# Cross attention: one exponential over two neighbouring banks of scores instead of one per bank

### What is the reference?

```python
q = (Q @ Wq + bq) / T
k = K @ Wk + bk
v = V @ Wv + bv
# reshaped to (b, n, 16 heads, 8)
scores = jnp.einsum('bqhd,bkhd->bhqk', q, k)
attn = jax.nn.softmax(scores, axis=-1)
out = jnp.einsum('bhqk,bkhd->bqhd', attn, v).reshape(b, -1, D_MODEL)
return out @ Wo + bo
```

### What was edited?

Units 0 and 1 share one exponential, and so do units 2 and 3: it waits for the second unit of the pair, reads two neighbouring banks (800 columns) and counts `exp_done` up by 2. For that the fourth bank of scores is bank 3 in place of bank 6, and the maxima use bank 6 in place of bank 3. TensorE's list is unchanged but for the banks.

```diff
-        QK_BANKS = (0, 1, 2, 6)
+        QK_BANKS = (0, 1, 2, 3)
...
-        MAX_BANKS, DEN_SLOT = (3, 4, 7), EARLY + 6
+        MAX_BANKS, DEN_SLOT = (6, 4, 7), EARLY + 6
...
                     for g in range(4):
                         unit = 4 * kt + g
-                        nc.scalar.wait_ge(unit_done, b * UNITS + unit + 1)
-                        nc.scalar.activation(PT[kt % 2][0:n, g * HT:(g + 1) * HT], PS[0:n, QK_BANKS[g], 0:HT], ACT.Exp).then_inc(exp_done, 1)
+                        if g % 2 == 0:
+                            nc.scalar.wait_ge(unit_done, b * UNITS + unit + 2)
+                            nc.scalar.activation(two(PT[kt % 2][0:n, g * HT:(g + 2) * HT]), PS[0:n, g:g + 2, 0:HT], ACT.Exp).then_inc(exp_done, 2)
                         if b > 0 and kt == 1 and g == 2:
                             reciprocals(b - 1)
```

### What did one profiled run look like?

One profiled execution on the slowest core, in us unless ns is written; L12 is line 12 of the kernel. 1 busy time (PEld: TensorE's weight loads), 2 busy tenths in 40 slices (PEclk: granted clock), 3 DMA queues, 4 the chain that ended last, 5 costly groups with the idle time before them and its releaser, 6 DMA issues.

```text
span 1014.1 us, 16309 instructions
## 1 busy us (share of the span) xinstructions
PE 911.2 (90%) x5516; PEld 552.1 (54%) x5558; DVE 682.6 (67%) x1033; ACT 589.7 (58%) x1150; POOL 420.0 (41%) x276
## 2 busy tenths in 40 slices
PE   6789989997499999999987986999999999999867
PEld 3345444552155555555644544776776776766444
DVE  4899789993888777778115635757857857753252
ACT  4577768775276777777955755453553453443345
POOL 3797757643102110010120120766766767766001
PEclk9799999997699999999997998999999999999999
DMA  2567777857285345343030002110110110100000
GB/s 70 182 234 261 237 250 226 308 179 202 51 237 142 98 126 136 87 127 82 2 95 6 1 1 63 56 30 30 58 29 29 58 29 0 30 1 0 1 1 17
DMA packets 54437, 95.66 MB, mean 94 GB/s; under 512 B 12433, under 2 KB 36913, under 8 KB 54242
## 3 DMA queue, kind: packets, MB, share of 16 engines
q1 hardware_dynamic: 48434, 71.79, 24.5%
q10 hardware_dynamic: 5936, 23.00, 6.3%
HBM read 78.01 MB, written 16.68 MB: 93 GB/s over the span
## 4 chain that ended last, share of the span: by engine, by line
PE 59%; ACT 6%; DVE 5%; issue 5%; POOL 2%; DMA 1%; SPq 0%; POOLq 0%; ACTq 0%; DVEq 0%
PE ps L1600 11%; PE ps L1623 10%; PE ps L1008 8%; PE ps L972 8%; PE ps L944 5%; PE ps L1564 3%; PE ps L1048 2%; PE ps L1361 2%; ACT arena L1464 2%; PE ps L1577 2%; POOL arena L1712 1%; PE ps L1641 1%; PE ps L1354 1%; PE ps L878 1%; ACT arena L887 1%
## 5 line engine op out<-in xcount | busy, mean ns | idle before, releaser
L1712 POOL TENSOR_TENSOR arena<-arena 128x800 f32<-128x800 f32 x96 | 185.1, 1928 | 110.2 <-ACT arena L1684 109.4
L1073 ACT ACTIVATE arena<-ps 128x400 f32<-128x400 f32 (+1 forms) x384 | 167.9, 503 | 61.9 <-PE ps L1008 59.1
L1118 DVE TENSOR_REDUCE arena<-ps 128x1 f32<-128x512 f32 (+3 forms) x273 | 162.4, 651 | 39.1 <-remote 23.0
L1684 ACT ACTIVATE arena<-arena 128x400 f32<-128x400 f32 x192 | 101.0, 536 | 133.5 <-DVE arena L1746 133.3
L1746 DVE TENSOR_TENSOR arena<-ps,arena 128x400 f32<-128x400 f32 x192 | 106.3, 568 | 88.5 <-PE ps L1623 88.4
L1600 PE MATMUL ps<-arena 128*128 128x400 f32 (+1 forms) x384 | 150.6, 501 | 0.4 <-issue 0.4
L607 POOL TENSOR_TENSOR arena<-arena 128x800 f32<-128x800 f32 x63 | 118.4, 1897 | 39.4 <-DVE arena L721 27.5
L721 DVE TENSOR_TENSOR_SCAN arena<-ps,arena 128x400 f32<-128x400 f32 x128 | 119.6, 976 | 13.9 <-ACT ps L473 7.6
L1008 PE MATMUL ps<-arena 97*128 97x200 bf16 (+1 forms) x768 | 118.4, 252 | 2.7 <-issue 1.0
L335 PE MATMUL ps<-arena,weights_mamba 128*128 128x400 f32 x256 | 97.1, 502 | 0.0
L1008 PEld LDWEIGHTS ps<-arena 97*128 97x128 bf16 (+1 forms) x768 | 63.2, 98 | 60.8 <-ACT arena L1073 33.1
(11 more groups left out here) (229 smaller groups left out, 1332.9 us busy)
## 6 DMA issues: line engine op xcount, KB each, us to landing
arena<-b_rows SPq DMA_DIRECT2D x64, 400.0 KB, 4.9
arena<-k_parts SPq DMA_DIRECT2D x48, 192.0 KB, 4.0
k_parts<-arena ACTq DMA_DIRECT2D x8, 1083.0 KB, 7.2
arena<-k_parts SPq DMA_DIRECT2D x48, 169.0 KB, 3.7
v_rows<-arena ACTq DMA_DIRECT2D x8, 816.0 KB, 10.1
arena<-v_rows SPq DMA_DIRECT2D x8, 816.0 KB, 6.1
ctxT<-ctx_t ACTq DMA_DIRECT2D x8, 722.0 KB, 9.0
ctxT<-ctx_t SPq DMA_DIRECT2D x8, 722.0 KB, 4.2
```

Source lines behind the costliest of these rows:

```text
L1073: nc.scalar.activation(PT[kt % 2][0:n, g * HT:(g + 1) * HT], PS[0:n, QK_BANKS[g], 0:HT], ACT.Exp).then_inc(exp_done, 1)
L1118: nc.vector.tensor_reduce(MX[0:m, t, c:c + 1], PS[0:m, max_bank(unit), 0:KC[c][1]], X_AXIS, ALU.max).then_inc(mx_read, 1)
L1684: nc.scalar.activation(PT5[kt % 2][0:n, g * HT:(g + 1) * HT], PT5[kt % 2][0:n, g * HT:(g + 1) * HT], ACT.Exp).then_inc(exp5, 1)
L1712: nc.gpsimd.tensor_tensor(DS[0:n, :], PT5[kt % 2][0:n, :], (ZERO if kt == 0 else DS)[0:n, :], ALU.add).then_inc(ds5, 1)
```

### What were the times without the change?

| | before |
|---|---|
| time, median of 3 (lowest to highest) | 1013.95 us (1011.26 to 1016.37) |
| the profiled execution: time, span of the trace | 1015.94 us, 1014.1 us |
| granted TensorE clock, mean | 0.963 of full speed |
| busy: TensorE matmul, weight load | 911.2 us (90%), 552.1 us |
| busy: VectorE, ScalarE, GpSimd | 682.6 us, 589.7 us, 420.0 us |
| exponentials of this stage, first and last start | 277.9 us, 509.0 us |
| ScalarE idle before them, waiting for scores | 59.1 us in 75 waits |

### What did the forecast say?

The prediction took a loop through ScalarE's paired exponential and TensorE's ordered matmuls to set each tile's pace: 14 us lost in tiles without maxima plus 5 us with them, together 19 us, giving 1033 us (1021 to 1045).

### Faster or slower?

Change in run time: +3.2%.

The changed kernel takes 1045.7 us (median of 4, 1043.52 to 1048.67) against 1015.16 us for the kernel before on the same chip. The ratio is 1.0322, with a 95% interval of 1.0292 to 1.0352: about 3.2% slower. (The two medians divide to 1.0301, inside that interval.)

A forecast was written before the change was run, and what follows sets the result against it.

The forecast's parts named there:

- The main cause: Loop of exponential over units 2 and 3, next tile's unit 2, value products and unit 3's scores: 2.30 us per tile.
- the rest of ScalarE's list: ScalarE's activations other than the exponentials: the prediction's sum has no term for them.
- a longer loop in tiles without maxima: In 28 of 96 key tiles, without maximum matmuls, the loop takes 2.30 us: about 0.5 us lost each, 14 us.
- in tiles with them: In 68 tiles with three or four maximum matmuls, 2.50 against 2.48 us before; 0.07 us lost each with jitter, 5 us.
- The old pace: Time per tile without maxima before the change: between 4 x 0.41 = 1.64 and 1.89 us.
- the step from unit 2 to the value products: Unit 2's part of the loop on TensorE: about 0.17 us, half of the 0.34 of one unit's matmuls.
- The exponential itself: ScalarE's exponential over 800 columns: about 0.88 us, hardly less than 2 x 0.41.
- the maximum matmul in it: One more TensorE matmul in the loop of tiles with maxima: about 0.2 us, making the loop 2.50 us.
- The banks: Moving the maxima's bank changes no order and counts zero.
- the strongest way to the other side: Exponential over 800 columns costs say 0.6 us, loop about 2.0 us, time about 1011 us; faster was given 4%.

### Why was the prediction right in its direction and wrong in its size?

The change gave two units of scores one exponential over 800 columns and so handed two PSUM banks back at once. The prediction was 1033 us (1021 to 1045) from 1014; the result was 1045.7 us, a ratio of 1.0322.

**The main cause, forecast and shown.** Unit 2 of the next key tile must wait for the exponential over units 2 and 3; unit 3's scores stand in TensorE's list behind the value products, which stand behind unit 2. So exponential, unit 2, value products and unit 3 form a loop whose steps follow one another, and it took 2.42 us per tile, from one start of the value products to the next, where the tiles without maxima had gone at 1.6 to 1.7 us in 23 of 28 cases and at 1.77 on average. With the value products moved behind unit 3, and the long exponentials kept, the kernel took 1017.0 us against 1044.8 for the change on the same base: 28 of its 33 us came back. TensorE's matmuls are busy in 90% of the span before and 88% after, yet it was the order of the work and not its amount that set the time. The Trainium skill says in "PSUM — Partial Sum Buffer", section "Engine vs sequencer instructions", that matmuls start and complete in program order while the other engines' queues are strict first in, first out; the trace agrees, with unit 3's scores 0.80 to 0.81 us behind the start of the value products in every turn.

**The step that failed most: the rest of ScalarE's list, counted as nothing.** The forecast of 19 us had two terms, a longer loop in tiles without maxima (14 us) and in tiles with them (5 us). The trace has 33.4 us, 14.4 more, and half of that is a term that the prediction lacks. It did not look at the two other activations in ScalarE's list. The logarithm of the denominators had stood behind unit 2's exponential; with the pair it stands behind the one over units 2 and 3, that waits for unit 3, which is behind the value products. The logarithm frees the bank that a maximum matmul writes next, and that matmul waited 1.08 us. From that tile's value products to the next ones it took 3.68 us in place of 2.48 in six batches, 7.2 us. With the logarithm moved ahead of the pair, and nothing else, that wait went, the distance was 2.64 us and the kernel took 1039.6 us against 1044.8. So 6.2 of the 7.2 us were the logarithm's, and 1.0 was the loop in that tile.

**The loop was also summed too short: tiles without maxima.** The prediction summed the loop to 2.30 us and took a loss of 0.5 us, 28 times, 14 us. Measured are 18.8 us, 0.67 each. The old pace that this implies, 1.80 us, was close to the measured mean of 1.77, though it was taken from bounds of 1.64 and 1.89 and not from several tiles in a row; most tiles had 1.6 to 1.7 and five had 1.9 to 2.6. The miss is mainly in the new pace, 2.44 us on average. Within the sum, the step from unit 2 to the value products was taken as half of a unit's matmul time, 0.17, and is 0.27 us; from the start of unit 3's scores to the exponential it is 0.44 us and not 0.39. The exponential itself was close: 0.88 forecast, 0.835 measured.

**Tiles with maxima.** The prediction had a loop of 2.50 against 2.48 us before and took 0.07 us, 68 times, 5 us. The loop is 2.64 us, too short in the sum by the same steps; the maximum matmul in it adds 0.22 us, as forecast with 0.2. The distances were 2.60 to 2.64 against 2.40 to 2.48 in 4 of 12 tiles of a batch, plus one that grew by 0.38; others, at 2.95 to 3.73 both before and after, lost nothing. Together that is 7.5 us outside the tiles of the logarithm. That the total comes near the forecast 5 is in part luck, as fewer tiles lost more each.

**The banks cost nothing.** The prediction counted the exchange of a score bank and a maxima bank as zero, and the new banks alone, with the old exponentials, gave a ratio to the kernel before of 1.0005 (0.9985 to 1.0026).

**The long exponential is not slow.** Its 835 ns are less than twice 503, and ScalarE was busy 11.7 us less in the whole kernel. What the prediction named as the strongest way to the other side, an exponential of some 0.6 us, did not come. The Trainium skill's "ScalarE: Activation LUTs", section "What ACT_TABLE_LOAD costs", gives 186 + 0.833 ns per column for such an activation and an overlap of about 93 ns back to back; by it an estimate is 519 ns for 400 columns and 852 for 800. The trace agrees in the slope, (835 - 503) / 400 = 0.83 ns, and about in the overlap (nine exponentials took 3.70 us, so they started 0.40 us apart and overlapped by 0.10), but both durations are some 16 ns shorter than the page's. The saving of one start per pair is small. With the pair's wait kept but two exponentials of 400 columns, the kernel was faster than the change, 1029.1 us against 1044.8, because unit 2's bank came back earlier and a tile took 2.02 us.

### What carries over to other kernels?

Before instructions are merged, ask what each of them released, and close the loop: the merged instruction, the first work that its release lets start, everything in order between that and the last input of the next merged instruction. Here 0.81 us of unrelated matmuls lay between the two inputs of a pair, so the saving of some 12 us of ScalarE's time came with a loss of 33 us. In this kernel it helped to let the work that feeds one merged instruction stand together in the producer's list: that gave back 28 us. Then go through the rest of the merged engine's list, since what stands behind the merged instruction can be late as well: here that was 7 of the 33 us.

### What did the runs show that was not expected?

An exponential over 800 columns in two neighbouring banks costs 835 ns against 503 ns for 400, and two of them back to back 1.57 us against 1.67 to 1.75 us for four of the short ones. The overlap of short activations had already hidden most of what merging could save. The distance into a tile without maxima was 2.41 to 2.43 us after the change in all but two of 28 cases (2.62 and 2.70), where before it varied from 1.6 to 2.6 in the last batch: one loop had come to set nearly every one of them.
